# A new order of work between the last scan and the next norm of a four-layer block

**Profiler page.** One profiled execution on the slowest core, in us unless ns is written; L12 is line 12 of the kernel. 1 busy time (PEld: TensorE's weight loads), 2 busy tenths in 40 slices (PEclk: granted clock), 3 DMA queues, 4 the chain that ended last, 5 costly groups with the idle time before them and its releaser, 6 DMA issues. The chain is left out here.

```text
span 2385.5 us, 23846 instructions
## 1 busy us (share of the span) xinstructions
PE 1958.9 (82%) x7336; PEld 933.1 (39%) x7336; DVE 1967.5 (82%) x2568; ACT 1225.4 (51%) x1764; POOL 1037.8 (44%) x561
## 2 busy tenths in 40 slices
PE   4688887878878788887888888788887878878788
PEld 2244244532435234452353423444244532535224
DVE  1868997789976998769987799867997689977898
ACT  4226852279323882248641585316852278423883
POOL 3231942339332491416804186041951339323491
PEclk9899998999989999999999999899998999989999
DMA  3002100020000200003000210002100020000200
GB/s 105 1 18 45 27 1 19 18 53 18 1 19 18 63 9 19 1 18 71 1 19 0 53 36 1 19 17 46 27 1 19 18 53 18 1 19 18 62 9 18
DMA packets 36214, 58.41 MB, mean 24 GB/s; under 512 B 7200, under 2 KB 26912, under 8 KB 36064
## 3 DMA queue, kind: packets, MB, share of 16 engines
q1 hardware_dynamic: 36064, 56.60, 9.5%
HBM read 14.64 MB, written 8.39 MB: 10 GB/s over the span
## 5 line engine op out<-in xcount | busy, mean ns | idle before, releaser
L628 POOL TENSOR_TENSOR arena<-arena 128x1024 f32<-128x1024 f32 x200 | 468.0, 2363 | 286.4 <-DVE arena L1343 265.1
L613 POOL TENSOR_TENSOR arena<-arena 128x1024 f32<-128x1024 f32 x96 | 226.0, 2358 | 607.3 <-DVE arena L1122 463.2
L1343 DVE TENSOR_TENSOR_SCAN arena<-PS,arena 128x1024 f32<-128x1024 f32 x144 | 321.6, 2277 | 5.2 <-issue 5.2
L1770 PE MATMUL PS<-arena,phasesum 128*32 128x512 f32 x832 | 307.3, 638 | 0.0
L669 ACT ACTIVATE h<-xs,neg_mr,rstd 128x256 f32<-128x256 f32 x192 | 99.6, 589 | 357.5 <-DVE neg_mr L1004 357.5
L1480 PE MATMUL PS<-arena,wqkv 128*128 128x512 f32 x432 | 215.2, 631 | 35.3 <-ACT arena L710 26.2
L1018 DVE TENSOR_TENSOR arena<-arena 128x1024 f32<-128x1024 f32 x162 | 192.3, 1241 | 46.2 <-POOL arena L580 44.2
L1498 PE MATMUL PS<-arena,headsum 128*32 128x512 f32 x756 | 154.3, 711 | 50.4 <-DVE arena L1018 31.6
L843 ACT ACTIVATE PS<-arena,theta 128x1024 int32<-128x1024 f32 x128 | 142.8, 1116 | 95.3 <-DVE arena L1283 55.3
L1126 DVE TENSOR_TENSOR arena<-PS,arena 128x1024 f32<-128x1024 f32 x112 | 135.0, 1217 | 64.0 <-PE PS L1584 48.9
L1447 PE MATMUL PS<-hT,w_in_q 128*128 128x512 f32 x256 | 139.5, 690 | 48.0 <-ACT arena L853 48.0
(11 more groups left out here) (187 smaller groups left out, 4024.9 us busy)
## 6 DMA issues: line engine op xcount, KB each, us to landing
arena<-arena SPq DMA_DIRECT2D x256, 128.0 KB, 2.4
x_in<-in_x_dram SPq DMA_DIRECT2D x9, 1024.0 KB, 5.3
out_dram<-arena SPq DMA_DIRECT2D x8, 1024.0 KB, 4.9
wqkv<-in_Wqkv_dram SPq DMA_DIRECT2D x1, 768.0 KB, 6.8
kernelof<-const_kernelof_dram SPq DMA_DIRECT2D x1, 512.0 KB, 5.9
xs<-in_W_in_q_dram SPq DMA_DIRECT2D x1, 512.0 KB, 8.2
mask<-const_mask_dram SPq DMA_DIRECT2D x1, 384.0 KB, 5.9
arena<-const_spread_dram SPq DMA_DIRECT2D x1, 384.0 KB, 6.6
```

Of the source, the lines that this page charges most:

```text
L613: pool.tensor_tensor(prods[:, u % NPROD], prods[:, u % NPROD], prods[:, (u - 1) % NPROD], ALU.add)\
L628: pool.tensor_tensor(g[:, part], g[:, part], qpT[:, q], ALU.mult).then_inc(done, 1)
L1343: dve.tensor_tensor_scan(g[:, a], flat, trig_ring[n % 3][:, a], 0.0, ALU.mult, ALU.add)\
L1770: mm = pe.matmul(PS[a:a + 32, 6 + hf], phasesum[:], num_ring[n % NNUM][:, part, HALF * hf:HALF * hf + HALF], start=(mh == 0 and part == 0) ...
```

**Starting point.**

| | us |
|---|---|
| Median of 3 runs (2389.13 to 2393.46) | 2391.08 |
| The profiled execution's own time | 2387.66 |
| Span of the profiled execution | 2385.5 |
| TensorE busy | 1958.9 (82%) |
| VectorE busy | 1967.5 (82%) |
| ScalarE busy | 1225.4 (51%) |
| GpSimd busy | 1037.8 (44%) |

**Computes.**

```python
x = x + ripple(norm(x))     # 11 offsets 0,1,2,4..512: softmax(q.k[t-o]) weights v[t-o];
                            # + a causal 7-tap convolution of v
                            # + linear attention: elu(q)+1, elu(k)+1, sums over all tokens
x = x + ffn(norm(x))        # sigmoid(xr @ Wr) * (relu(xk @ Wk)**2 @ Wv), xr/xk mix x with the token before
x = x + phase(norm(x))      # cumulative sums over time of weighted cos/sin, times queries, silu, @ W_out
x = x + ffn(norm(x))        # the same weights again
```

**Modification.**

- The loop's border moves: a turn now begins after the first norm (`rest`: first ffn, phase) and ends with `attend`: the phase layer's end, the last ffn, and the next sequence's scores, softmax, value products and norm, in one written order for each of VectorE, TensorE and ScalarE. The loop runs seven times; the eighth sequence's `rest` and `attend` stand behind it, without work for a ninth sequence.
- All 21 score products are on VectorE; GpSimd only clears the pads.
- `tap` and `accumulate` take one channel half `c` at a time, and are put between single spread weights.
- The first value products wait for the score sums that free their own buffer, no longer for all 21.

```diff
-NPOOL = 3
-SCORE_GROUPS = ((0, 1, 2, 3), (4, 5, 6, 7), (8, 9), ...
+SCORE_GROUPS = ((0, 1, 2), (3, 4, 5, 6), (7, 8, 9), ...
...
 # GpSimd
-            def score(seq, u):
-                if u == 0:
-                    pool.wait_ge(qkv_sb, nth(seq, qkv_sb, 12))
-                b = PAD - OFFS[u]
-                pool.tensor_tensor(prods[:, u], qT[:, :, 0:HALF], kT[:, :, b:b + HALF], ALU.mult).then_inc(qk_pool, 1)
...
+                        if n == NUNIT - 1:
+                            pool.wait_ge(ibc_psum, nth(seq, ibc_psum, 4))
...
 # VectorE, the order (in the first attend without the seq lines, in the last without the nxt lines)
+            def attend(seq, nxt, ffn=True, ahead=True):
+                last_product(seq)
+                score(nxt, 0)
+                scaled_y(seq, 0); scaled_y(seq, 1); gated_y(seq, 0)
+                score(nxt, 1); score(nxt, 2)
+                gated_y(seq, 1); scaled_y(seq, 2); scaled_y(seq, 3); gated_y(seq, 2); gated_y(seq, 3)
+                score(nxt, 3)
+                residual(seq, 2, 0, ...); residual(seq, 2, 1, ...); moments(seq, 3, xs, 0)
+                score(nxt, 4); score(nxt, 5)
+                shift_of(seq, 3, 0)
+                residual(seq, 2, 2, ...); residual(seq, 2, 3, ...); moments(seq, 3, xs, 1)
+                score(nxt, 6)
+                shift_of(seq, 3, 1); mix_keys(seq, 1, 0); mix_gates(seq, 1, 0)
+                score(nxt, 7) ... score(nxt, 13)
+                mix_keys(seq, 1, 1); score(nxt, 14); mix_gates(seq, 1, 1)
+                score(nxt, 15); elu(nxt, 0); score(nxt, 16); soft_max(nxt, 0)
+                score(nxt, 17); score(nxt, 18)
+                ffn_out(seq, 1, 0); elu(nxt, 1); soft_norm(nxt, 0); ffn_out(seq, 1, 1)
+                score(nxt, 19); ffn_out(seq, 1, 2); score(nxt, 20)
+                soft_rest(nxt, 0); ffn_out(seq, 1, 3)
+                dve.memset(fkv[:, :, :, 2 * P:2 * P + 1], 1.0)
+                soft_last(nxt, 0); elu(nxt, 2); soft_max(nxt, 1); elu(nxt, 3)
+                values(nxt, 0, 0); values(nxt, 0, 1); low_state(nxt); values(nxt, 0, 2)
+                soft_norm(nxt, 1); low_z(nxt); values(nxt, 0, 3); values(nxt, 0, 4)
+                soft_rest(nxt, 1); values(nxt, 0, 5) ... values(nxt, 0, 7)
+                soft_last(nxt, 1); values(nxt, 0, 8) ... values(nxt, 1, 5)
+                residual(nxt, 0, 0, wo_psum, 2); values(nxt, 1, 6) ... values(nxt, 1, 8)
+                residual(nxt, 0, 1, wo_psum, 3); values(nxt, 1, 9) ... values(nxt, 1, 11)
+                moments(nxt, 1, xs, 0); shift_of(nxt, 1, 0); mix_keys(nxt, 0, 0)
...
-                    if u == 0:
-                        dve.wait_ge(qk_summed, nth(seq, qk_summed, 21))
+                if u < 3:
+                    dve.wait_ge(qk_summed, nth(seq, qk_summed, 19 + u))
...
 # TensorE, a part of its order
+                    tap(nxt, 0, 2, 0)
+                    spread_weight(nxt, 0, 3)
+                    spread_weight(nxt, 0, 4)
+                    low(nxt, 0)
+                    accumulate(nxt, 0, 0, 0)
+                    low(nxt, 1)
+                    tap(nxt, 0, 2, 1)
+                    spread_weight(nxt, 0, 5)
+                    spread_weight(nxt, 0, 6)
+                    low(nxt, 2)
+                    spread_weight(nxt, 0, 7)
+                    accumulate(nxt, 0, 0, 1)
...
-            with pe.Fori(0, NSEQ) as seq:
-                ripple(seq)
-                ffn(seq, 0)
-                transpose_h(seq, 2, 0)
-                phase(seq)
-                transpose_h(seq, 3, 0)
-                ffn(seq, 1)
+            attend(None, 0, ffn=False)
+            with pe.Fori(0, NSEQ - 1) as seq:
+                rest(seq, True)
+                attend(seq, seq + 1)
+            rest(NSEQ - 1, False)
+            attend(NSEQ - 1, None, ahead=False)
```

More of the change, by code:

```diff
@@ L615, in ripple, with phase @@
                                 .then_inc(wv_pool, 1)
-            def phase(seq):
+            def phase(seq, more):
                 for n in range(NUNIT):
@@ L636, in _, with rest @@
             phase_weights()
-            for u in range(NPOOL):
-                score(0, u)
-            with pool.Fori(0, NSEQ) as seq:
-                ripple(seq)
-                rstd_of(seq, 1)
-                rstd0_of(seq + 1)
-                rstd_of(seq, 2)
-                phase(seq)
[L645 to L651, removed]
-                rstd_of(seq, 3)
+            ripple(0)
+            rstd_of(0, 1, (0,))
+            def rest(seq, more):
+                rstd_of(seq, 1, (1,))
+                if more:
+                    rstd0_of(seq + 1)
+                rstd_of(seq, 2)
+                phase(seq, more)
+                if more:
+                    clear_pads()
+                rstd_of(seq, 3)
+                if more:
+                    ripple(seq + 1)
+                    rstd_of(seq + 1, 1, (0,))
+            with pool.Fori(0, NSEQ - 1) as seq:
+                rest(seq, True)
+            rest(NSEQ - 1, False)
         @block.scalar
@@ L875, in phase_project, with phase_units @@
                 projected(seq, 7)
[L877 to L886, removed]
+            def phase_units(seq, more):
                 rounded(seq, 1)
@@ L935, in _ @@
             act.activation(log_time[:], log_time[:], ACT.Copy, scale=slope[:, 7:8]).then_inc(pro_act, 1)
[L936 to L946, removed]
+            def attend(seq, nxt, ffn=True, ahead=True):
+                if ahead:
+                    exp_part(nxt, 0)
+                    exp_part(nxt, 1)
+                if ffn:
+                    tanh_y(seq, 0)
+                    tanh_y(seq, 1)
+                    y_out(seq, 1, 0)
+                    y_out(seq, 1, 1)
+                    tanh_y(seq, 2)
+                    tanh_y(seq, 3)
+                    normalise(seq, 3, xs, 0)
+                    evacuate_hT(seq, 3, 0)
+                    normalise(seq, 3, xs, 1)
+                if ahead:
+                    relu_part(nxt, 0)
+                if ffn:
+                    evacuate_hT(seq, 3, 1)
+                    ffn_keys(seq, 1, 0)
+                if ahead:
+                    scores_out(nxt, 0)
+                if ffn:
+                    ffn_gate(seq, 1, 0)
+                if ahead:
+                    relu_part(nxt, 1)
+                if ffn:
+                    ffn_gate(seq, 1, 1)
+                    ffn_keys(seq, 1, 1)
+                    ffn_gate(seq, 1, 2)
+                    ffn_gate(seq, 1, 3)
+                if ahead:
+                    softmax_exp(nxt, 0)
+                    exp_part(nxt, 2)
+                    relu_part(nxt, 2)
+                    exp_part(nxt, 3)
+                    relu_part(nxt, 3)
+                    high_part(nxt, 0)
+                    fkv_out(nxt, 0)
+                    fkv_out(nxt, 1)
+                    middle_part(nxt, 0)
+                    fkv_out(nxt, 2)
+                    scores_out(nxt, 1)
+                    fkv_out(nxt, 3)
+                    fkv_out(nxt, 4)
+                    fkv_out(nxt, 5)
+                    fkv_out(nxt, 6)
+                    fkv_out(nxt, 7)
+                    evacuate_w3T(nxt, 0, 0)
+                    evacuate_w3T(nxt, 0, 1)
+                    softmax_exp(nxt, 1)
+                    low_out(nxt, 0)
+                    high_part(nxt, 1)
+                    low_out(nxt, 1)
+                    middle_part(nxt, 1)
+                    low_out(nxt, 2)
+                    evacuate_w3T(nxt, 1, 0)
+                    evacuate_w3T(nxt, 1, 1)
+                    low_out(nxt, 3)
+                    sums_to_channels(nxt, 0)
+                    normalise(nxt, 1, xs, 0)
+                    sums_to_channels(nxt, 1)
+                    evacuate_hT(nxt, 1, 0)
@@ new lines, in gated_y, with attend @@
+            def gated_y(seq, n):
+                c, a = n // 2, HALF * (n % 2)
+                y = yT[:, c, a:a + HALF]
+                dve.wait_ge(tanh_ready, nth(seq, tanh_ready, n + 1))
+                dve.scalar_tensor_tensor(y, thT[:, c, a:a + HALF], 1.0, y, ALU.add, ALU.mult)\
+                    .then_inc(ys_ready, 1)
+            def attend(seq, nxt, ffn=True, ahead=True):
+                if ffn:
+                    last_product(seq)
+                if ahead:
+                    score(nxt, 0)
+                if ffn:
+                    scaled_y(seq, 0)
+                    scaled_y(seq, 1)
+                    gated_y(seq, 0)
+                if ahead:
+                    score(nxt, 1)
+                    score(nxt, 2)
+                if ffn:
+                    gated_y(seq, 1)
+                    scaled_y(seq, 2)
+                    scaled_y(seq, 3)
+                    gated_y(seq, 2)
+                    gated_y(seq, 3)
+                if ahead:
+                    score(nxt, 3)
+                if ffn:
+                    residual(seq, 2, 0, wout_psum, WOUT_BANK[0])
+                    residual(seq, 2, 1, wout_psum, WOUT_BANK[1])
```

(224 more changed lines are left out.)

761 lines of the change are left out of this document (317 added, 444 removed).

**Forecast.** The prediction took the in-order handshake of VectorE and TensorE, neither full, to bound the kernel between last scan and next norm. It summed 2391 - 8 - 18 - 52 = 2313 us, 8 in 10 between 2265 and 2352.

**Outcome.** Faster: a run takes 5.1% less time than it did.

The kernel after takes 2267.55 us (median of 4 runs, 2266.32 to 2278.03) against 2390.2 us before (4 runs, 2389.13 to 2393.46): a ratio of 0.9494, 95% interval 0.9465 to 0.9524, or 122.7 us less. The profiled executions differ by 121.0 us of span (2385.5 and 2264.5), and the timelines of VectorE say where.

What follows compares the result with a forecast made beforehand.

Steps and rivals of the forecast that it cites:

- largest term: New order between last scan and next norm: gain 7 us times 7.5 sequences, about 52 us.
- The kind of gain: Value stage: about 15 us per sequence are value products waiting for TensorE's spread weights or GpSimd sums; new order brings weights sooner.
- 6 to 8 of the 26 idle us back, since TensorE's own 64 us are near: Softmax and value products: VectorE idles 26 of 79 us per sequence; 6 to 8 return, limited by TensorE's 64.0 us busy.
- The three products that left GpSimd: Per sequence, three products cost VectorE 3.7 us; the gating step loses about 4 us spent beside GpSimd's products: even.
- The start: Kernel start: first score on VectorE, not behind GpSimd's product, begins about 12 us earlier; three more products cost 3.7; gain 8 us.
- The end: Last 65 us: unread ninth-sequence work of some 26 us goes, waits come bare; 15 us plus 3 for moments, gain 18 us.
- the three terms: Gains of 8 us at the start, 18 us at the end and about 52 us from the new order per sequence.
- the range: Whole kernel time between 2265 and 2352 us, given 8 in 10, around a forecast of 2313 us.

**Why the prediction was right in kind and its largest term too small.**

The main cause of the 122.7 us is the new order between the last scan and the next norm, and of that above all the order of the value stage, the stretch from a sequence's first value product to its last. It fell from 63.8 to 49.3 us on the mean, in each of the eight sequences by about as much. With the old order of the value stage alone put back, the kernel took 2342.8 us instead of 2267.6, 75.2 us more; with the old order of the stage ahead of it alone (gating, last ffn, scores, softmax) 2325.9 us, 58.3 us more. The second figure is more than that stage's share: the mix of old and new took 74.3 us there per sequence, the kernel before 71.5 and the kernel after 66.9. Work that left VectorE explains little: in the value stage its busy time fell from 48.8 to 46.4 us per sequence, while its idle time fell from 15.1 to 2.7.

- **The kind of gain.** The forecast was that VectorE's value products wait for TensorE's spread weights, about 15 us per sequence, and that the order lets these come sooner. That held: those waits fell from 122 to 19 us in the whole kernel. The forecast named one means, taps and sums split by channel half, and that was not the carrier: with both halves together again the kernel took 2284.1 us, 16.5 us more.
- **The step that failed: "6 to 8 of the 26 idle us back, since TensorE's own 64 us are near".** That term, 52 us in all, measured about 103: per sequence 14.5 us in the value stage and 4.6 us ahead of it, less 1.75 us at the norm, which is 121.2 us for seven sequences, and 15.0 us in the first value stage, less 32.8 us that the loop's border cost at its new place. TensorE's busy time was taken as a floor and was not one, and most of the gain was its idle time: from the last product to the next key mixing of one sequence TensorE's idle time fell from 24.7 to 12.0 us and its busy time from 115.8 to 110.7. That busy time held matmuls at a lower clock, and stood behind waits that VectorE had made: TensorE waited 5.56 us at the sum of z, the divisor of the linear attention, for two elu that VectorE took among the value products, and behind that wait the granted clock was 0.61 for 7.1 us, a mix of the levels 2.4 and 1.2 GHz. Putting only those two elu ahead, in the otherwise old stage, brought 31.1 us (2342.8 to 2311.7); the forecast did not name them. The other 44.1 us of the stage's 75.2 are the rest of its order on TensorE, VectorE and ScalarE, which no run took apart. The undone parts overlap and needn't add up to the whole.
- **The three products that left GpSimd: even, as forecast.** The four instructions of the gating step fell from 1.74 to 0.69 us each, 4 us per sequence, and the products cost VectorE 3.6. With the products back on GpSimd and all else new, the kernel took 2280.9 us, 13.4 us more, but a sequence's stretch from the last product to the key mixing was nearly the same (123.6 and 123.2 us, 3.0 us in seven sequences); the start made 6.5 us of the difference, the scans 3.1 and the end 1.6. The Trainium skill's page "SBUF — State Buffer", section "SBUF: two separate sides", says that VectorE and GpSimd share one port pair as an exclusive lock that blocks the loser, among others where a VectorE instruction has two inputs in SBUF and the GpSimd one reads SBUF. The trace agrees: the same VectorE instruction, which reads two such inputs, took 0.69 us without and 1.63 us with GpSimd's products beside it.
- **The start: 8 us forecast, 3.9 measured.** VectorE's first score did come 12.0 us earlier (50.27 for 62.27 us), but the first value product only 3.9 us earlier (95.40 for 99.29 us). Three more products and two elu now lie ahead of it on VectorE, about 6 us at 1.2 us each. The elu alone did not delay it: with the old value stage, where they are not ahead, it came at 95.80 us, behind waits for TensorE.
- **The end: 18 us forecast, 15 measured.** From the last product on, 64.12 became 50.56 us, 13.6 us less; the missing moments of a ninth sequence and the last scans give some 1.5 more. As forecast, the layer's own waits come bare: VectorE is busy 28.3 of those 50.6 us.
- **What the forecast left out: the loop's border.** It moved from ahead of the value stage to the middle of the first norm. There VectorE has 2.29 and 1.80 us of issue time in front of its first two instructions of a turn, and the stretch from key mixing to the first scan is 64.1 us in a turn entered by a jump and 58.8 us in the first, which runs the same code without one; against the kernel before, this stretch is 32.8 us longer in all eight sequences. It is a shift more than a new cost. At the old place VectorE waited 0.66 us for ScalarE in the first turn and about 4.1 us in each of the seven behind a jump, 23.8 us more in all, and that wait is gone. So most of the 4.6 us per sequence gained ahead of the value stage is the border, and moving it cost some 9 us on balance. The Trainium skill's page "Runtime: NRT & Kernel Launch", section "Instruction fetch mechanics", says that a taken branch whose target lies outside the loaded pages stalls the engine until they are fetched. The trace agrees in that the two waits stand only behind the jump; that it is the fetch, no run here shows.

Two parts of the change were not run by themselves: that the first value products wait only for the sums that free their own buffer, and the ninth sequence's missing work.

Taken together, the three terms were of the right sign, but the largest was too small by half and the start's twice too large. That the range held is partly luck: 2267.6 us lies 2.6 us above its lower bound of 2265, and without the forgotten 32.8 us at the border's new place the time would have been near 2235 us, outside it.

**What to carry to other kernels.**

Where two engines hand work to each other in a fixed order, ask of each wait what the waiting engine still has behind it: two instructions of 1.2 us each on an engine with slack kept another one idle for 5.56 us per sequence, and moving them was worth 31 us in the kernel. Put what another engine's blocking step needs ahead of the work that only competes with it, and do not take a busy time read at a reduced clock, with waits between, for a floor. A loop's border costs where it falls, here some 24 us in seven turns at the old place and 33 us in six at the new one, so count it in when code moves across it.

**What the runs showed of the hardware that was not expected.**

- After a wait of TensorE the price goes on behind it. The kernel before had a granted clock of 1.00 in the 6.4 us ahead of 969.59 us, in which TensorE had stood 2.69 us already. After 0.61 us of matmuls came the wait of 5.56 us, and in the 7.1 us behind it the clock was 0.61: 0.50, which is 1.2 GHz, up to 981.00 us, and 1.00 again from 982.90 us on. The sixteen matmuls right behind the wait took 1.93 us there and 1.39 us in the kernel after, behind a wait of 2.02 us. Over the whole stretch from the last product to the next key mixing the same TensorE work was 115.8 us busy before and 110.7 after.
- The same wait of about 2 us did not always cost the same: with the elu ahead in the old stage the sixteen matmuls behind 2.07 us took 1.94 us, and another wait of 3.08 us lay shortly before it; in the kernel after, where none did, they took 1.39. That the earlier wait made the difference is argued and not shown by a run.
- One jump per turn showed as two issue waits on VectorE, 2.29 and 1.80 us, in front of two successive instructions of the new turn, and at the old border as a wait of VectorE for ScalarE, 4.08 us where the turn without a jump had 0.66.
